# Row-normalised graph layer on one core: the table moves behind the work buffers, a filler stands in front, and six buffers start at multiples of 2048 bytes

## The chip, the cores and the metric

One Trainium2 chip, one core of it. The time is device microseconds of one execution; the kernel before was run three times and the median counts. Each run moves 272.70 MB in from the chip's main memory and 4.19 MB out.

## The reference, cut to what matters

```python
def reference(x, adj, L0_gnn_W):          # x 8192x128, adj 8192x8192, W 128, all float32
    h = adj @ (x * L0_gnn_W)              # 8192x128
    y = x + h
    m = mean(y, axis=-1); v = var(y, axis=-1)
    return (y - m) / sqrt(v + 1e-5)
```

## The kernel before, in words

The big matrix `adj` is cut into 256 tiles of 512 rows of the result by 512 of the summed index. A tile stands in SBUF as 128 partitions by 4 chunks by 512 float32, which is 1 MB, or 8192 bytes in each partition. There are 16 groups (512 rows of the result each) and 16 parts (512 of the summed index each). The first four groups are worked on together, one part after another, and each later group by itself.

For each tile t the work is:

- **SP (SyncE)** issues the load of `raw[t % 8]` (line 164) as soon as tile t-8 has been split. In the first 64 tiles it also loads the parts of `x` into `work` (line 152).
- **ACT (ScalarE)** writes `a_hi`, the tile rounded to the matmul's short float format (line 193). It waits for the load and for TensorE to be done with the tile four before.
- **DVE (VectorE)** writes `a_lo = raw - a_hi` (line 258), the rounding's remainder.
- **PE (TensorE)** runs 12 matmuls of 128 x 128 weights by 512 moving columns into one bank of `sums`: for each of the 4 chunks `x_hi` by `a_hi` (line 362) and `x_lo` by `a_hi` (line 364), then for each chunk `x_hi` by `a_lo` (line 368). The weights are `x_hi` and `x_lo`, 512 bytes in each partition per chunk, loaded anew for each matmul; the moving operand is one chunk of `a_hi` or `a_lo`, 2048 bytes in each partition.

Behind a finished group come: ACT copies its sums to `work[:, 0]` with the weights W as scale (199), PE turns the four 128 x 128 blocks by means of the identity in `consts_sb` (377), DVE adds the rows of x (residual 266, sum 271) and takes statistics (276 to 295), ACT centres and scales (210, 214), SP stores. This is spread over later tiles by the constants `..._AFTER`; only for the last group nothing is left to hide it.

Every engine's order is written out by hand, and semaphores join the engines. There is no planner.

The SBUF tensors are laid one behind the other in the order of lines 86 to 101. The first free byte of a partition is 16512, and each tensor begins at a multiple of 32. Start bytes in each partition, with the remainder by 2048:

| tensor | bytes | start before | remainder | start after | remainder |
|---|---|---|---|---|---|
| filler | 1920 | - | - | 16512 | 128 |
| x_hi | 32768 | 16512 | 128 | 18432 | 0 |
| x_lo | 32768 | 49280 | 128 | 51200 | 0 |
| consts_sb | 516 | 82048 | 128 | 223232 | 0 |
| raw | 65536 | 82592 | 672 | 83968 | 0 |
| a_hi | 32768 | 148128 | 672 | 149504 | 0 |
| a_lo | 32768 | 180896 | 672 | 182272 | 0 |
| work | 8192 | 213664 | 672 | 215040 | 0 |

The nine small tensors of the statistics follow (96 bytes and less).

Of the kernel before, what the change touches and what calls it, by code (L numbers as in the profile page):

```python
# [10 lines left out]
P = 128  # L11
# [5 lines left out]
TOGETHER = 4  # L17
XIN = 4
EPS = 1e-5


TURN_AFTER = 1
# [28 lines left out]
def resnorm_program(nc, x, adj, consts, out):  # L51
# [27 lines left out]
    with ExitStack() as ctx:  # L79
        def sb(name, shape, dt=F32):  # L80
            return ctx.enter_context(nc.sbuf_tensor(name, shape, dt))

        def sem(name):
            return ctx.enter_context(nc.semaphore(name))

        x_hi = sb("x_hi", [P, PARTS * CHUNKS, F], F32R)
        x_lo = sb("x_lo", [P, PARTS * CHUNKS, F], F32R)
        consts_sb = sb("consts_sb", [P, P + 1])
        raw = sb("raw", [P, RAW, CHUNKS, ROWS])
        a_hi = sb("a_hi", [P, SPLIT, CHUNKS, ROWS], F32R)  # L90
        a_lo = sb("a_lo", [P, SPLIT, CHUNKS, ROWS], F32R)

        work = sb("work", [P, XIN, CHUNKS, F])
        stats = sb("stats", [P, BLOCKS, 6])
        moments = sb("moments", [P, BLOCKS, 2])
        var = sb("var", [P, BLOCKS])
# [152 lines left out]
        def _(vec):  # L249
# [28 lines left out]
            def variance(g):  # L278
# [3 lines left out]
                vec.wait_ge(moments_made, (g + 1) * BLOCKS)  # L282
                vec.tensor_scalar(var[:, :], moments[:, :, 1], EPS, None, ALU.add).then_inc(var_made, 1)

# [140 lines left out]
```

## Time and profile before

| what | us |
|---|---|
| median of 3 runs | 747.11 (745.62 to 747.36) |
| the profiled execution, its own time | 746.18 |
| span of its profile, first to last instruction | 744.4 |
| outside the span | 1.78 |
| PE busy | 729.1 (98%) |
| DVE busy | 633.4 (85%) |
| ACT busy | 544.0 (73%) |
| DMA, mean rate over the span | 373 GB/s |

The busy time of PE counts matmuls whose ends are modelled and which overlap, so it says that TensorE hardly ever stood without work, and not how fast it worked. How fast is read from the spacing of the matmuls in the chain of waits.

### The profile page before, as it was taken

Reading aid. Unit: us, or ns where it says so; the run is one execution under the profiler, and the core shown is the slowest. Engines: PE = TensorE matmul, PEld = TensorE weight load, DVE = VectorE, ACT = ScalarE, POOL = GpSimd, SP = SyncE. Lnnn points to the kernel's source line nnn. Section 1 sums busy time; section 2 is a strip of 40 time slices with the busy share of each in tenths; the row PEclk is TensorE's granted clock in tenths of the full one; section 3 lists DMA queues with packets and bytes.
Section 4 is the critical chain, followed back from the end, with each engine's and each line's share of the span. In section 5 each row is a group of like instructions: output and inputs, shape, how many; then the busy total and the mean of one; then the engine's idle time right before and its main releaser. Section 6 shows DMA issues by size and latency. Waiting matters only on the chain.

```text
span 744.4 us, 7909 instructions
## 1 busy us (share of the span) xinstructions
PE 729.1 (98%) x3136; PEld 584.4 (79%) x3136; DVE 633.4 (85%) x537; ACT 544.0 (73%) x437; POOL 0.2 (0%) x4
## 2 busy tenths in 40 slices
PE   5999999999999999999999999999999999999996
PEld 3888888888888888888888888888888888888884
DVE  4888998887998989989889798887879888798894
ACT  5777777676787777787787776877767777677772
POOL 0000000000000000000000000000000000000000
PEclk9999999999999999999999999999999999999999
DMA  8999999999999999999999999999999999999940
GB/s 300 418 420 419 419 418 420 420 417 421 422 402 420 367 367 397 363 381 389 375 372 383 356 375 392 355 390 382 391 372 361 374 385 388 388 357 370 381 166 14
DMA packets 42660, 277.40 MB, mean 373 GB/s; under 512 B 4736, under 2 KB 5632, under 8 KB 9984
## 3 DMA queue, kind: packets, MB, share of 16 engines
q1 hardware_dynamic: 42624, 276.91, 94.1%
q8 instruction: 24, 0.39, 0.2%
q14 instruction: 12, 0.10, 0.0%
HBM read 272.70 MB, written 4.19 MB: 372 GB/s over the span
## 4 chain that ended last, share of the span: by engine, by line
PE 97%; DMA 1%; ACT 0%; SPq 0%; DVE 0%; issue 0%; ACTq 0%; DVEq 0%
PE sums L364 32%; PE sums L362 32%; PE sums L368 32%; DMA raw<-adj_l 1%; PE turned L377 1%; ACT a_hi L193 0%; SPq L160 0%; SPq L159 0%; DVE stats L276 0%; DVE work L271 0%; ACT work L210 0%; ACT work L243 0%; PE turned L399 0%; ACTq L79 0%; ACT work L214 0%
## 5 line engine op out<-in xcount | busy, mean ns | idle before, releaser
L258 DVE TENSOR_TENSOR a_lo<-raw,a_hi 128x2048 fp32r<-128x2048 f32 x255 | 576.7, 2287 | 90.8 <-ACT a_hi L193 90.1
L193 ACT ACTIVATE a_hi<-raw 128x2048 fp32r<-128x2048 f32 x255 | 485.3, 1917 | 151.2 <-PE sums L368 125.7
L362 PE MATMUL sums<-a_hi,x_hi 128*128 128x512 f32 x1020 | 404.4, 396 | 2.1 <-ACT a_hi L193 2.1
L364 PE MATMUL sums<-a_hi,x_lo 128*128 128x512 f32 x1020 | 404.5, 397 | 0.0
L368 PE MATMUL sums<-a_lo,x_hi 128*128 128x512 f32 x1020 | 279.1, 395 | 0.0
L362 PEld LDWEIGHTS sums<-a_hi,x_hi 128*128 128x128 f32 x1020 | 191.7, 188 | 48.5 <-ACT a_hi L193 2.7
L364 PEld LDWEIGHTS sums<-a_hi,x_lo 128*128 128x128 f32 x1020 | 191.9, 188 | 46.6
L368 PEld LDWEIGHTS sums<-a_lo,x_hi 128*128 128x128 f32 x1020 | 191.4, 188 | 47.0
L199 ACT ACTIVATE work<-sums,consts_sb 128x512 f32<-128x512 f32 x15 | 10.2, 680 | 29.0 <-PE sums L368 29.0
L210 ACT ACTIVATE work<-work,moments 128x128 f32<-128x128 f32 x62 | 19.7, 391 | 0.8 <-DVE nrstd L295 0.8
L214 ACT ACTIVATE work<-work,nrstd 128x128 f32<-128x128 f32 x62 | 19.8, 392 | 0.0
L271 DVE TENSOR_TENSOR work<-turned,work 128x256 f32<-128x256 f32 x32 | 12.0, 417 | 7.5 <-PE turned L399 7.5
L276 DVE BATCH_NORM_STATS2 stats<-work 128x6 f32<-128x128 f32 x64 | 15.2, 281 | 0.0
L266 DVE TENSOR_TENSOR work<-x_hi,x_lo 128x512 f32<-128x512 f32 x16 | 10.9, 684 | 0.0
L253 DVE TENSOR_TENSOR x_lo<-work,x_hi 128x512 fp32r<-128x512 f32 x15 | 10.3, 684 | 0.0
L186 ACT ACTIVATE x_hi<-work 128x512 fp32r<-128x512 f32 x15 | 9.2, 614 | 0.0
L383 PE MATMUL sums<-a_hi,x_hi 128*128 128x512 f32 x4 | 3.0, 747 | 6.2 <-ACT a_hi L222 6.2
L377 PEld LDWEIGHTS turned<-consts_sb,work 128*128 128x128 f32 x60 | 7.5, 140 | 2.0
L377 PE MATMUL turned<-consts_sb,work 128*128 128x128 f32 x60 | 9.0, 272 | 0.0
L243 ACT ACTIVATE work<-sums,consts_sb 128x256 f32<-128x256 f32 x2 | 0.8, 470 | 9.2 <-PE sums L368 9.2
L383 PEld LDWEIGHTS sums<-a_hi,x_hi 128*128 128x128 f32 x4 | 1.2, 298 | 7.4 <-ACT a_hi L222 7.3
L303 DVE TENSOR_TENSOR a_lo<-raw,a_hi 128x512 fp32r<-128x512 f32 x4 | 2.8, 692 | 4.5 <-ACT a_hi L222 4.5
(24 smaller groups left out, 38.4 us busy)
## 6 DMA issues: line engine op xcount, KB each, us to landing
raw<-adj_l SPq DMA_DIRECT2D x255, 1024.0 KB, 7.7
work<-x_l SPq DMA_DIRECT2D x15, 256.0 KB, 17.2
out_l<-work SPq DMA_DIRECT2D x15, 256.0 KB, 7.9
raw<-adj_l SPq DMA_DIRECT2D x4, 256.0 KB, 4.6
work<-x_l SPq DMA_DIRECT2D x4, 64.0 KB, 3.4
out_l<-work SPq DMA_DIRECT2D x2, 128.0 KB, 1.7
consts_sb<-consts_l SPq DMA_DIRECT2D x1, 64.5 KB, 19.7
```

The costliest lines, as they stand in the source:

```text
L193: act.activation(a_hi[:, t % SPLIT], raw[:, t % RAW], ACT.Copy).then_inc(hi_made, 1)
L210: act.activation(o_sb[:, b], z[:, b], ACT.Identity, bias=moments[:, b, 0:1], scale=-1.0).then_inc(rows_centred, 1)
L214: act.activation(o_sb[:, b], o_sb[:, b], ACT.Copy, scale=nrstd[:, b:b + 1]).then_inc(rows_made, 1)
L253: vec.tensor_tensor(x_lo[:, cs], work[:, k % XIN], x_hi[:, cs].bitcast(F32), ALU.subtract).then_inc(x_lo_made, 1)
L258: vec.tensor_tensor(a_lo[:, t % SPLIT], raw[:, t % RAW], a_hi[:, t % SPLIT].bitcast(F32), ALU.subtract).then_inc(lo_made, 1)
L266: vec.tensor_tensor(xr, x_hi[:, cs].bitcast(F32), x_lo[:, cs].bitcast(F32), ALU.add).then_inc(residual_made, 1)
L271: vec.tensor_tensor(z[:, bs], turned[:, half, 0:BLOCKS // 2], xr[:, bs], ALU.add).then_inc(z_made, 1)
L276: vec.bn_stats(stats[:, b], z[:, b]).then_inc(stats_made, 1)
L362: pe.matmul(sums[:, bank], x_hi[:, k * CHUNKS + c], a_hi[:, slot, c], start=(k == 0 and c == 0), stop=False)
L364: pe.matmul(sums[:, bank], x_lo[:, k * CHUNKS + c], a_hi[:, slot, c], start=False, stop=False)
L368: mm = pe.matmul(sums[:, bank], x_hi[:, k * CHUNKS + c], a_lo[:, slot, c], start=False, stop=(k == PARTS - 1 and c == CHUNKS - 1))
L377: t = pe.transpose(turned[:, b // (BLOCKS // 2), b % (BLOCKS // 2)], yT[:, b * P:(b + 1) * P], ident)
```

## The change

The table `consts_sb` is allocated behind `work` in place of in front of `raw`, and a tensor of 480 floats that nothing reads or writes is allocated in front of `x_hi`. Nothing else is edited: the instructions, their order, shapes, waits and queues are the same, and only the start bytes differ, as in the table above.

```diff
+TAKEN = 16512
+LINE = 2048
...
+        sb("before_line", [P, (LINE - TAKEN % LINE) // 4])
         x_hi = sb("x_hi", [P, PARTS * CHUNKS, F], F32R)
         x_lo = sb("x_lo", [P, PARTS * CHUNKS, F], F32R)
-        consts_sb = sb("consts_sb", [P, P + 1])
         raw = sb("raw", [P, RAW, CHUNKS, ROWS])
         a_hi = sb("a_hi", [P, SPLIT, CHUNKS, ROWS], F32R)
         a_lo = sb("a_lo", [P, SPLIT, CHUNKS, ROWS], F32R)
 
         work = sb("work", [P, XIN, CHUNKS, F])
+        consts_sb = sb("consts_sb", [P, P + 1])
         stats = sb("stats", [P, BLOCKS, 6])
```

## Rows read from the trace of the kernel before

**Rows 1.** The page, part 4: the chain that ended last, by engine and line.
```profile
PE 97%; DMA 1%; ACT 0%; SPq 0%; DVE 0%; issue 0%; ACTq 0%; DVEq 0%
PE sums L364 32%; PE sums L362 32%; PE sums L368 32%; DMA raw<-adj_l 1%; PE turned L377 1%; ACT a_hi L193 0%; SPq L160 0%; SPq L159 0%; DVE stats L276 0%; DVE work L271 0%; ACT work L210 0%; ACT work L243 0%; PE turned L399 0%; ACTq L79 0%; ACT work L214 0%
```
**Rows 2.** The chain in order of time: start us, us, what.
```profile
4.48 7.84 DMA raw<-adj_l
...
18.09 1.01 PE sums L368 x4
20.96 0.93 PE sums L368 x4
...
476.02 0.93 PE sums L368 x4
...
478.82 0.93 PE sums L368 x4
...
735.76 0.94 PE sums L368 x4
```
**Rows 3.** The chain around one turn, 213 to 221 us.
```profile
215.52 0.44 PE turned L377 x4
```
**Rows 4.** Groups of instructions, shapes apart: busy us, mean ns of one, idle before.
```profile
L258 DVE TENSOR_TENSOR a_lo<-raw,a_hi 128x2048 fp32r<-128x2048 f32 x255 | 576.7, 2287 | 90.8 <-ACT a_hi L193 90.1
L193 ACT ACTIVATE a_hi<-raw 128x2048 fp32r<-128x2048 f32 x255 | 485.3, 1917 | 151.2 <-PE sums L368 125.7 <-DMA raw<-adj_l 25.0
...
L362 PE MATMUL sums<-a_hi,x_hi 128*128 128x512 f32 x1020 | 404.4, 396 | 2.1 <-ACT a_hi L193 2.1
L364 PE MATMUL sums<-a_hi,x_lo 128*128 128x512 f32 x1020 | 404.5, 397 | 0.0
L368 PE MATMUL sums<-a_lo,x_hi 128*128 128x512 f32 x1020 | 279.1, 395 | 0.0
```
**Rows 5.** Weight loads of line 362 in detail: ns min/median/max.
```profile
L362 PEld LDWEIGHTS sums<-a_hi,x_hi x1020: 187/187/329, 14.3 to 734.9; 128*128 128x128 f32 x170
```
**Rows 6.** Timeline of PE, 14.2 to 18.8 us: start, us, what.
```profile
15.32 0.63 PE L362 MATMUL sums<-a_hi,x_hi 128*128 128x512 f32 x1
15.75 0.63 PE L364 MATMUL sums<-a_hi,x_lo 128*128 128x512 f32 x1
...
17.03 0.63 PE L362 MATMUL sums<-a_hi,x_hi 128*128 128x512 f32 x1
```
**Rows 7.** Stretches: us, busy us of PE, PEld, DVE, ACT, POOL, clock, DMA share, GB/s.
```profile
14.00:18.60 4.60, 4.29 (x11) 3.43 (x12) 4.12 (x2) 2.80 (x3) 0.00 (x0) 1.00 1.03 431
18.60:235.00 216.40, 216.40 (x934) 173.89 (x933) 191.24 (x127) 161.94 (x106) 0.00 (x0) 1.00 1.02 418
235.00:735.00 500.00, 500.00 (x2173) 402.25 (x2172) 430.96 (x384) 370.35 (x312) 0.00 (x0) 1.00 0.93 362
```
**Rows 8.** Who waited for whom: us in total, times, longest.
```profile
ACT a_hi L193 <- PE sums L368: 125.7, 148, 1.3
DVE a_lo L258 <- ACT a_hi L193: 90.1, 94, 3.3
ACT a_hi L193 <- DMA raw<-adj_l: 25.0, 29, 1.9
```
**Rows 9.** DVE and ACT operations in detail: ns min/median/max.
```profile
L253 DVE TENSOR_TENSOR x_lo<-work,x_hi x15: 683/684/687, 22.1 to 174.6; 128x512 fp32r<-128x512 f32 x15
...
L266 DVE TENSOR_TENSOR work<-x_hi,x_lo x16: 683/684/685, 182.9 to 729.7; 128x512 f32<-128x512 f32 x16
...
L303 DVE TENSOR_TENSOR a_lo<-raw,a_hi x4: 691/692/693, 5.6 to 10.5; 128x512 fp32r<-128x512 f32 x4
...
L186 ACT ACTIVATE x_hi<-work x15: 610/613/619, 19.8 to 172.2; 128x512 fp32r<-128x512 f32 x15
...
L222 ACT ACTIVATE a_hi<-raw x4: 631/631/637, 4.9 to 9.9; 128x512 fp32r<-128x512 f32 x4
```

## The prediction

> **What bounds the kernel now.** I read the chain of waits on the page first, since only what stands on it can move the end. 97% of the span is PE, and nearly all of that is the three matmul lines 362, 364 and 368 with 32% each [rows 1]. Next I read the same chain in order of time, to see how the 97% is spent. From tile to tile it steps by 478.82 - 476.02 = 2.80 us, and the first full step, at 20.96, is like that one [rows 2]. A tile has 12 matmuls, so they start 2.80 / 12 = 0.2333 us apart. Then the groups of instructions: lines 364 and 368 have no idle time at all before them and line 362 has 2.1 us in the whole run [rows 4]. TensorE is fed without a gap, and the time is a count of matmuls times their spacing.
>
> The span is made of these terms. Until the last four matmuls of tile 1 start: 18.09. To the same place in tile 255: 254 steps of 2.80, which is 711.2, and 15 turns of 0.44, which is 6.6 [rows 2, 3]. From there to the end: 744.4 - 735.76 = 8.64. Together 744.5 against a span of 744.4; the rows' rounding is the rest.
>
> The list of waits and the table by stretches tell what else runs close. ACT waits 125.7 us for TensorE, DVE waits 90.1 us for ACT, and ACT waits 25.0 us for loads [rows 8]. Of these only the 2.1 us reach PE. DVE has work for 431.0 of 500 us in the long stretch, ACT for 370.4 [rows 7]. The loads run at 418 GB/s with the DMA engines full until about 235 us, while they make up the late start and bring x as well; later they bring only what PE uses, 362 GB/s [rows 7].
>
> **The change, part by part.** No instruction, no wait and no queue position is added, removed or moved; the only thing that can change is how long an instruction or a transfer takes at another address. So each kind is priced by itself.
>
> *The filler.* It costs bytes only. No instruction touches it: 0 us.
>
> *DVE and ACT.* The remainders before let two kinds of operation be compared at one shape. Line 253 reads work (remainder 672) and x_hi (128) and takes 684 ns; line 266 reads x_hi and x_lo, both at 128, and takes 684; line 303 has all three operands at 672 and takes 692 [rows 9]. On ACT, 128x512 into x_hi takes 613 ns and into a_hi 631 [rows 9]. If the whole of that difference came from the address, a tile's DVE operation would lose some 8 ns and ACT's some 18. Both are hidden by PE: a tile gives each of them 2.80 us, and DVE, the fuller one, has (500 - 431.0) / 500 = 14% left, about 0.39 us in each tile [rows 7]. If that cover were gone, the 255 tiles would be worth 255 x 8 ns = 2.0 us on DVE and 255 x 18 ns = 4.6 us on ACT. The bounds for the path are 0 and 0. What is not hidden is the end behind the last matmul, 8.64 us of short operations; at 8 to 18 ns for each of about twenty in a row it would be 0.16 to 0.36 us. I take 0.1 us of gain and keep 0 to 0.4.
>
> *The transfers.* They are now full at 418 GB/s and reach 431 in one short stretch [rows 7]. If aligned destinations let them always run at the higher one, the load on the path at the start, 7.84 us [rows 2], shortens by 7.84 x (1 - 418 / 431) = 0.24 us. The rest of the loads have buffers eight tiles deep in front of PE and stay hidden. As bounds I keep 0 and, if all that PE still waits for ACT at line 362 were gone, 2.1 us [rows 4]. I take 0.1, near the lower one, since loads that start one after the other by SP's issue are only partly set by their rate.
>
> *The matmuls.* There are 3 x 1020 = 3060 of them [rows 4], so each ns of spacing is worth 3.06 us, which is 0.41%. This is the one open price. The moving operands go from remainder 672 to 0 and the weights from 128 to 0. What the rows say of it: the weights of the four chunks lie 512 bytes apart, at 128, 640, 1152 and 1664 before the change, and the loads of line 362 take 187 ns at their least and 187 in the middle [rows 5]. Weights at four places in a 2048-byte line thus load alike. The moving operand always stood at 672, so no row shows it elsewhere. Its three lines have means of 396, 397 and 395 ns, within 2 ns of each other, although they pair different tensors [rows 4]. The bounds are therefore set wide. Upward, the spacing could lose its whole excess. In the first stage the matmuls started (17.03 - 15.32) / 4 = 0.4275 us apart [rows 6], which is 512 columns at 1.2 GHz (0.4267) with nothing over, though the table by stretches shows the clock as 1.00 there already [rows 7]. In the main stage the granted clock is 1.00, so 512 columns at 2.4 GHz are 0.2133, and 0.0200 us is over. That 20 ns shows only at the upper level, so it isn't work of the array; it looks like something that feeds it and keeps its own pace. Whether that depends on the start address no row tells. The value I take is 0, since it is nearest to what rows can compare: different weights and tensors, one spacing.
>
> Sum: 746.18 of the profiled execution - 0.1 - 0.1 = 746.0. That execution lies 0.93 below the median of the runs shown, so for the median I set 746.9.
>
> **Rivals.** *A, nothing measurable (the forecast): 746.9.* Spacing stays 0.2333, and only fractions of a us move at both ends. For it: 97% of the chain is matmuls that never wait [rows 1, 4], and their count and shape stay.
>
> *B, faster: the excess of 20 ns comes wholly or partly from moving operands that start off a larger boundary.* For it: the excess is real, and it is not in the array. Against it: a start address adds at most a piece at an operand's edge, and 20 ns are the time of 48 columns out of 512, far more than an edge. B1, 2 ns or less: down to 741. B2, some 5 ns: 747.1 - 15.3 = 731.8. B3, all 20: 747.1 - 61.2 = 685.9, but then a tile takes 2.56 us and its 1.049 MB need 410 GB/s, and with the parts of x in the first 64 tiles 435, above the 418 of [rows 7]; those tiles would take 2.67, so 64 x 0.11 = 7 us come back: about 693.
>
> The Trainium skill (TensorE: Matmul & The Clock Gate, Part 1, "Wait — 56ns, not 53.3ns?") gives back-to-back matmuls of 512 columns a start-to-start of 215.7 ns at the upper level. The trace differs, with 233.3; if the start address were the reason, the sum by that page would be 747.1 - 3060 x 0.0176 = 693.2. The page doesn't say that addresses matter, and its streams need not load new weights each time. Speaking against B, the Trainium skill (SBUF — State Buffer, "SBUF: two separate sides", Door 1) describes lines of 16 bytes as what a read pays for; 672 and 128 are both multiples of 16, so by it the change gives nothing. No run here shows the width of a line.
>
> *C, slower: weights and moving operand now get in each other's way.* The only relative place that changes is that of x_hi, x_lo and the table towards all the rest: raw, a_hi, a_lo and work shift together. So a new conflict must lie in line 362 to 368, where the next weights are read while a chunk streams, and both now start at the same remainder in one chunk of four. It decides once a load takes more than the 233 - 187 = 46 ns that it has to spare [rows 5], or once it holds up the stream itself. One to 1.5 ns of spacing: 750 to 751.7. Five ns: 762. The far bound is the load's longest row, 329 ns [rows 5]: 329 - 187 - 46 = 96 ns, 294 us in all; nothing points there. Against C: the weights' four places read alike before.
>
> *D, the change does not do what it says.* If x_hi didn't start at 18432, the offsets would be others, but the case falls under A, B or C.
>
> **How the numbers follow.** Three runs of this kernel lie 0.23% apart, so 0.3%, or 2.2 us, is about what can be told from no change. A has 0.68. B has 0.21: B1 0.06, B2 0.10, B3 0.05. C has 0.11: the 1 to 1.5 ns case 0.06, more 0.05. So faster by over 0.3% is 0.21, within it 0.68, slower 0.11. A, B1 and the small case of C hold 0.80, and they reach from 741 to 751.5; that is the range. Left out are B2, B3 and the large case of C, 0.20.
>
> **What the profile after would show.** The step from tile to tile in the chain at 2.80 us confirms A; 2.74 would be B2, 2.56 to 2.67 B3, 2.82 the small case of C. The rate of the full stretch above 425 GB/s would show that the transfers gained. Line 193 falling from its mean of 1917 ns by some 18, or line 258 from 2287 by some 8 [rows 4], with the end unmoved, would show that operand addresses matter to ACT or DVE and that PE hides it. What makes the prediction wrong is any change of the matmul spacing by 1 ns or more, and nothing else that I can find.

## The result, and the profile after

The change made the kernel faster: 727.82 us (727.2 to 728.95, 4 runs) against 747.24 before (745.62 to 747.77, 4 runs), a ratio of 0.9746 with a 95% interval of 0.973 to 0.9763. That is 19.4 us, outside the range of 741 to 751.5 and on the side to which the prediction gave 0.21.

The page of the profile after, its first line and the chain by engine and line:

```profile
span 725.4 us, 7909 instructions
...
PE 97%; DMA 1%; ACT 0%; SPq 0%; DVE 0%; issue 0%; ACTq 0%; DVEq 0%
PE sums L367 32%; PE sums L369 32%; PE sums L373 32%; DMA raw<-adj_l 1%; PE turned L382 1%; ACT a_hi L198 0%; SPq L165 0%; SPq L164 0%; DVE stats L281 0%; DVE work L276 0%; ACT work L215 0%; ACT work L248 0%; PE turned L404 0%; ACTq L82 0%; ACT work L219 0%
```

The picture is that of [rows 1]: the same three matmul lines, five lines further down in the file, set the end, and there are as many instructions. So the work didn't move to another engine. The chain of after in order of time shows where the time came from:

```profile
4.47 8.59 DMA raw<-adj_l
...
18.63 0.93 PE sums L373 x4
...
475.02 0.91 PE sums L373 x4
...
477.74 0.91 PE sums L373 x4
...
716.81 0.92 PE sums L373 x4
```

The step from tile to tile is 477.74 - 475.02 = 2.72 us where it was 2.80 [rows 2]: 12 matmuls at 226.7 ns, not 233.3. From tile 1 to tile 255 the chain takes 716.81 - 18.63 = 698.2 against 735.76 - 18.09 = 717.7, which is 19.5 less; 254 steps of 0.08 would be 20.3, and the tiles with a turn give back the rest. The start took 0.5 us longer (18.63) and the end is the same (725.4 - 716.81 = 8.59). The whole gain is in the spacing.

The groups of instructions of after, then the weight loads of line 367 in detail (ns min/median/max), the timeline of PE in the first stage, and two stretches:

```profile
L263 DVE TENSOR_TENSOR a_lo<-raw,a_hi 128x2048 fp32r<-128x2048 f32 x255 | 575.4, 2286 | 72.7 <-ACT a_hi L198 71.6
L198 ACT ACTIVATE a_hi<-raw 128x2048 fp32r<-128x2048 f32 x255 | 483.9, 1916 | 134.6 <-PE sums L373 101.3
L367 PE MATMUL sums<-a_hi,x_hi 128*128 128x512 f32 x1020 | 399.5, 392 | 2.1 <-ACT a_hi L198 2.1
```
```profile
L367 PEld LDWEIGHTS sums<-a_hi,x_hi x1020: 187/188/334, 15.1 to 716.0; 128*128 128x128 f32 x170
```
```profile
16.07 0.63 PE L367 MATMUL sums<-a_hi,x_hi 128*128 128x512 f32 x1
...
17.78 0.62 PE L367 MATMUL sums<-a_hi,x_hi 128*128 128x512 f32 x1
```
```profile
18.60:235.00 216.40, 216.40 (x960) 179.19 (x959) 196.53 (x129) 167.31 (x117) 0.00 (x0) 1.00 1.01 425
235.00:720.00 485.00, 483.43 (x2158) 399.70 (x2156) 426.23 (x386) 365.00 (x304) 0.00 (x0) 1.00 0.93 370
```

Three things are to be seen. DVE and ACT take what they took [rows 4]: 2286 ns for 2287, and 1916 for 1917. A weight load lasts 187 to 188 ns as before [rows 5], though the matmuls are closer together: here the reported duration of a load doesn't show what it costs the stream. And in the first stage, before the spacing halves, four matmuls take 17.78 - 16.07 = 1.71 us, 0.4275 each, to the digit what they took before [rows 6]. That is 512 columns at 1.2 GHz, the lower of the two clock levels, although the table by stretches has 1.00 for the first stage before too [rows 7], so there the level is read from the spacing. The gain shows only at the upper level (granted clock 1.00 in the two stretches here).

### The profile page after: what moved, and what is told of

It reads as the page before. It is cut to its first block, busy times and chain, and to the rows that moved or that the text cites. A ratio compares the mean times of both kernels' runs of the same rounds, so it can differ in the third digit from the quotient of the medians.

```text
span 725.4 us, 7909 instructions
## 1 busy us (share of the span) xinstructions
PE 709.2 (98%) x3136; PEld 585.3 (81%) x3136; DVE 632.3 (87%) x537; ACT 542.6 (75%) x437; POOL 0.2 (0%) x4
## 4 chain that ended last, share of the span: by engine, by line
PE 97%; DMA 1%; ACT 0%; SPq 0%; DVE 0%; issue 0%; ACTq 0%; DVEq 0%
PE sums L367 32%; PE sums L369 32%; PE sums L373 32%; DMA raw<-adj_l 1%; PE turned L382 1%; ACT a_hi L198 0%; SPq L165 0%; SPq L164 0%; DVE stats L281 0%; DVE work L276 0%; ACT work L215 0%; ACT work L248 0%; PE turned L404 0%; ACTq L82 0%; ACT work L219 0%
## 5 line engine op out<-in xcount | busy, mean ns | idle before, releaser
L263 DVE TENSOR_TENSOR a_lo<-raw,a_hi 128x2048 fp32r<-128x2048 f32 x255 | 575.4, 2286 | 72.7 <-ACT a_hi L198 71.6
L198 ACT ACTIVATE a_hi<-raw 128x2048 fp32r<-128x2048 f32 x255 | 483.9, 1916 | 134.6 <-PE sums L373 101.3
L367 PE MATMUL sums<-a_hi,x_hi 128*128 128x512 f32 x1020 | 399.5, 392 | 2.1 <-ACT a_hi L198 2.1
L369 PE MATMUL sums<-a_hi,x_lo 128*128 128x512 f32 x1020 | 397.8, 390 | 0.0
L373 PE MATMUL sums<-a_lo,x_hi 128*128 128x512 f32 x1020 | 272.7, 389 | 0.0
L388 PE MATMUL sums<-a_hi,x_hi 128*128 128x512 f32 x4 | 2.8, 710 | 7.1 <-ACT a_hi L227 7.1
## 6 DMA issues: line engine op xcount, KB each, us to landing
consts_sb<-consts_l SPq DMA_DIRECT2D x1, 64.5 KB, 19.4
```

What stands on the lines that cost most here:

```text
L198: act.activation(a_hi[:, t % SPLIT], raw[:, t % RAW], ACT.Copy).then_inc(hi_made, 1)
L263: vec.tensor_tensor(a_lo[:, t % SPLIT], raw[:, t % RAW], a_hi[:, t % SPLIT].bitcast(F32), ALU.subtract).then_inc(lo_made, 1)
L367: pe.matmul(sums[:, bank], x_hi[:, k * CHUNKS + c], a_hi[:, slot, c], start=(k == 0 and c == 0), stop=False)
L369: pe.matmul(sums[:, bank], x_lo[:, k * CHUNKS + c], a_hi[:, slot, c], start=False, stop=False)
L373: mm = pe.matmul(sums[:, bank], x_hi[:, k * CHUNKS + c], a_lo[:, slot, c], start=False, stop=(k == PARTS - 1 and c == CHUNKS - 1))
```

## The experiments

A word on the addresses: what is called distance below is the start of the weights minus the start of the moving operand, taken by 256 bytes. Chunks of weights lie 512 bytes apart and chunks of a_hi and a_lo 2048, so all matmuls of a line have one distance. Before, it is 128 - 672 = -544, which is 224; after, it is 0. Steps given to the ns are worked out from the starts of the matmuls in the trace: from the first matmul of a tile to the first of the next, as means over tiles without a turn. The rows shown are rounded to 10 ns and mark the last four matmuls of a tile. Where every tile is alike the two ways agree; where the distance changes from tile to tile they can differ by some 10 ns.

### One operand moved: e1, e2, e3, e4

The edit of e1 on the kernel before, and of e2 on the changed one:

```diff
+        sb("step", [P, 8])
         raw = sb("raw", [P, RAW, CHUNKS, ROWS])
```

The edit of e3, on the changed kernel:

```diff
-        sb("before_line", [P, (LINE - TAKEN % LINE) // 4])
+        sb("before_line", [P, (LINE - TAKEN % LINE) // 4 + 8])
...
+        sb("rest", [P, 504])
         raw = sb("raw", [P, RAW, CHUNKS, ROWS])
```

The edit of e4, on the changed kernel:

```diff
+        sb("step", [P, 8])
         a_lo = sb("a_lo", [P, SPLIT, CHUNKS, ROWS], F32R)
+        sb("rest", [P, 504])
         work = sb("work", [P, XIN, CHUNKS, F])
```

Expected of e1: 

> The order of before, with 32 unused bytes behind the table: raw, a_hi, a_lo and work go from remainder 672 to 704 by 2048, which is a multiple of 64 but not of 128; x_hi, x_lo and the table stay at 128. Block theory (a moving operand is fetched in blocks of 64 bytes, and one that starts off a block touches 33 in place of 32, at 6.67 ns each): the step per tile is 2.72 us and the time 727.8. Large boundary (128 bytes or more is needed): 2.80 and 747.2. Weights theory (the move of x_hi and x_lo from 128 to 0 is what counted): 2.80 and 747.2. Pair theory (weights and moving must share a remainder by 2048): 2.80 and 747.2. If the transfers need destinations at 256, the full stretch stays at 418 GB/s; if 64 is enough, 425.

Expected of e2: 

> The order of after, with 32 unused bytes in front of raw: x_hi and x_lo stay at 0, and raw, a_hi, a_lo, work and the table lie at remainder 32 by 2048. Block theory and large boundary: 2.80 us a tile, 747.2, and the full stretch at 418 GB/s. Weights theory: 2.72 and 727.8. Pair theory: 2.80.

Expected of e3: 

> The order of after, with x_hi and x_lo 32 bytes further (remainder 32, off every multiple of 64) and everything from raw on at multiples of 2048. Block theory for the moving operand alone: 2.72 us a tile and 727.8. If the weights are read through the same path and pay for a ninth block too: 2.80 and 747.2. Weights theory and pair theory: 2.80 and 747.2.

Expected of e4: 

> The order of after, with only a_lo at remainder 32 and all else at 0. Block theory: 8 matmuls of a tile at 226.7 ns and 4 at 233.3, so 2.747 us a tile and 727.8 + 255 x 0.0267 = 734.6. Weights theory: 727.8. If one operand off the boundary spoils the whole tile's stream: 747.2.

Measured: e1 734.14 us (ratio to before 0.9824, 0.9805 to 0.9843), e2 747.05 (0.9998, 0.9989 to 1.0008), e3 747.15 (1.0004, 0.9993 to 1.0015), e4 743.47 (0.9948, 0.9933 to 0.9963). The chain of each, in this order, by the last four matmuls of successive tiles:

```profile
477.16 0.92 PE sums L369 x4
479.90 0.92 PE sums L369 x4
482.65 0.92 PE sums L369 x4
```
```profile
477.38 0.93 PE sums L374 x4
480.18 0.93 PE sums L374 x4
```
```profile
476.99 0.93 PE sums L374 x4
479.79 0.93 PE sums L374 x4
```
```profile
477.15 0.94 PE sums L375 x4
479.94 0.94 PE sums L375 x4
```

The steps are 2.747, 2.80, 2.80 and 2.787 us. No theory had all of it. The third run is the telling one: there only the weights are off, every moving operand lies at a multiple of 2048, and the whole gain is gone. With the second, where only the moving side is off, it is gone too. Either operand can spoil it, and before, where neither lies at a multiple of 2048, costs no more. The first gives a value in between that no boundary of 64 bytes explains, and the fourth is dearer than the sum of 8 good and 4 bad matmuls (2.747). The block theory fell here. A new one took its place: what counts is how far apart the two operands lie.

### Absolute or relative: f1

```diff
-        sb("before_line", [P, (LINE - TAKEN % LINE) // 4])
+        sb("before_line", [P, (LINE - TAKEN % LINE) // 4 + 8])
```

Expected: 

> The order of after with the filler 32 bytes longer: every buffer lies at remainder 32 by 2048, so weights and moving operands still share their remainder. Absolute theory (an operand off a 64-byte boundary costs 6.67 ns a matmul, weights or moving alike, and not twice, since before and the last two runs stood at 2.80): 2.80 us a tile, 747.2. Relative theory (what counts is the distance from the weights to the moving operand by some power of two): 2.72 us a tile, 727.8.

Measured: 726.81 us, ratio 0.9734 (0.9717 to 0.975). The chain:

```profile
477.13 0.91 PE sums L373 x4
479.85 0.91 PE sums L373 x4
```

2.72 us, with every buffer 32 bytes off every larger boundary. The multiples of 2048 aren't needed, nor any other: the distance is what counts. The boundary theory, which is rival B of the prediction, is refuted by this run alone for every boundary over 32 bytes; one of 32 bytes or less was already met before the change, where every buffer started at a multiple of 32.

### The price of each distance: f2, f3, f4, h1

f3 pads the parts of x_hi and x_lo on the changed kernel, and h1 does so with 4 in place of 16; the class Parts only picks the chunks of a part:

```diff
-        x_hi = sb("x_hi", [P, PARTS * CHUNKS, F], F32R)
+        x_hi = Parts(sb("x_hi", [P, PARTS, CHUNKS * F + 16], F32R))
```

f2 pads the slots of a_hi and a_lo, and f4 does so with 4 in place of 16:

```diff
-        a_hi = sb("a_hi", [P, SPLIT, CHUNKS, ROWS], F32R)
+        a_hi = sb("a_hi", [P, SPLIT, CHUNKS * ROWS + 16], F32R)
+        a_hi = a_hi[:, :, 0:CHUNKS * ROWS].rearrange("p s (c r) -> p s c r", c=CHUNKS)
```

Expected of f2: 

> The order of after, with 64 unused bytes behind each of the four slots of a_hi and a_lo: the moving operands of tile t lie at remainder 64 x (t modulo 4), that is 0, 64, 128 and 192, the weights at 0. The steps of four tiles in a row read the price of each. If 64 bytes is all that counts: 2.72 for each of the four, 727.8. If 128 counts too, as the 2.747 of the first run hints (its moving operands lay at 64 by 128): 2.72, 2.747, 2.72, 2.747 and 731. If the distance by a larger power of two counts, four different steps.

Expected of f3: 

> The order of after, with 64 unused bytes behind each part of x_hi and x_lo: the weights of part k lie at remainder 64 x k, from 0 to 960, the moving operands at 0. In the groups from the fifth on, 16 tiles in a row read the price of 16 distances. If 64 bytes is all that counts: 2.72 for all. If 128 counts: 2.72 and 2.747 in turn. If some distance avoids the excess wholly, one of the 16 steps is below 2.72, down to 12 x 0.2133 = 2.56.

Expected of f4: 

> The order of after, with 16 unused bytes behind each of the four slots of a_hi and a_lo: moving operands at remainders 0, 16, 32 and 48. Block of 64 bytes: 2.72, 2.80, 2.80, 2.80 us, mean 2.78, so 727.8 + 255 x 0.06 = 743. Block of 32 bytes: 2.72, 2.80, 2.72, 2.80. If the price grows with the distance from the boundary: four different steps.

Expected of h1: 

> The order of after, with 16 unused bytes behind each part of x_hi and x_lo: the weights of part k lie 16 x k bytes from the moving operand's remainder, 0 to 240, the whole turn of 256. In the groups from the fifth on, 16 tiles in a row read the whole curve. Distance theory: 2.73 at 0, 2.80, 2.79 and 2.75 at 64, 128 and 192 as in the scan by 64. If 64-byte blocks are all that counts between, the values stay flat within a block or jump to one value off it; if a distance between the blocks avoids the collisions, its step is below 2.72.

One run each: f2 740.38, f3 738.55, f4 743.54 and h1 742.21 us. In f3 the weights move by 64 bytes from part to part. Its chain, parts 3 to 8 of one group (a tile ends where its four last matmuls do, so its step is start and length of this row minus those of the row above):

```profile
471.25 0.92 PE sums L389 x4
474.00 0.91 PE sums L389 x4
476.77 0.93 PE sums L389 x4
479.56 0.94 PE sums L389 x4
482.32 0.92 PE sums L389 x4
485.07 0.91 PE sums L389 x4
```

Part 4 ends at 474.91, 2.74 after part 3; part 5 at 477.70, 2.79; part 6 at 480.50, 2.80; part 7 at 483.24, 2.74; part 8 at 485.98, 2.74. Over all groups the steps are 2.731 for parts 4, 8 and 12, 2.797 for 5, 9 and 13, 2.792 for 6, 10 and 14, and 2.753 for 7, 11 and 15, each within 1 ns (from first matmul to first matmul, so part 7 reads 2.753 here and 2.74 in the rows). The pattern repeats every four parts, so the period is 256 bytes: distance 0 is cheapest, then 192, and 64 and 128 cost nearly the whole 2.80. e1 had 128 - 704 = -576, which is 192, and 2.747: the in-between value finds its place.

f2 moves the other operand. Its chain, from slot 1 to slot 1, that is distances 192, 128, 64, 0 and 192:

```profile
466.94 0.92 PE sums L377 x4
469.72 0.93 PE sums L377 x4
472.51 0.93 PE sums L377 x4
475.28 0.91 PE sums L377 x4
478.04 0.92 PE sums L377 x4
```

By the ends of the rows the steps are 2.78, 2.80, 2.75 and 2.77; over all tiles 2.763 at 192, 2.795 at 128, 2.796 at 64 and 2.742 at 0. Within 11 ns the same four prices come out, whichever operand is moved.

h1 takes the turn of 256 bytes in steps of 16. Its chain, from part 12 to part 0 of the next group (distances 192, 208, 224, 240, 0):

```profile
498.61 0.92 PE sums L389 x4
501.40 0.93 PE sums L389 x4
504.20 0.93 PE sums L389 x4
506.96 0.91 PE sums L389 x4
509.68 0.91 PE sums L389 x4
```

208 and 224 cost 2.80 each, 240 costs 2.74 and 0 costs 2.72. Over all groups distances 0, 16 and 240 stand at 2.725, 2.728 and 2.740, 176 and 192 at 2.755 and 2.752, and the other eleven between 2.780 and 2.813. None lies below distance 0. f4, which moves the moving operand by 16 bytes, gave no plateau: 2.765, 2.777, 2.805 and 2.793 at distances 0, 240, 224 and 208. So 240 costs 2.777 in f4 and 2.740 in h1.

The starts of single matmuls show why the prices of mixed kernels lie a little off. After a change of distance the spacing needs some matmuls to settle. In f3 the matmuls of a tile at 0 follow one another after 236, 228, 233, 231 and 226 ns at first and then go on with 227, 227 and 226 in turn, as those of the changed kernel do all the time; a tile at 192 settles at 229, 232 and 226 in turn, as e1 does. The eight matmuls of e4 on a_hi, all at distance 0, take 241, 224, 231, 236, 228, 233, 230 and 227: the last five are those of f3 within 1 ns, so the spacing has just settled when a_lo comes and upsets it again. That is why e4 is dearer than its sum. In h1 the tiles at 16 and at 240 run at 227, 227 and 226 once settled, so there they are as good as 0. In f4 the tile at 240 keeps a pattern of 230, 228, 234 and 235 to its end. So in steps of 16 the distance alone doesn't set the spacing; whether the tile before or the operand that was moved makes the difference was not tried, and neither was 240 in a kernel of its own.

### Each part of the change alone: g1, g2

g1, on the changed kernel:

```diff
-        sb("before_line", [P, (LINE - TAKEN % LINE) // 4])
         x_hi = sb("x_hi", [P, PARTS * CHUNKS, F], F32R)
```

g2, on the kernel before:

```diff
+        sb("before_line", [P, 480])
         x_hi = sb("x_hi", [P, PARTS * CHUNKS, F], F32R)
```

Expected of g1: 

> One part of the change alone: the table behind the work buffers, no filler. Every buffer from x_hi to work then lies at remainder 128 by 2048, so the distance from moving operand to weights is 0. Distance theory (what counts is weights minus moving operand by 256 bytes, since the 16 parts repeated every 256): 2.72 us a tile and 727.3, the whole gain without the multiples of 2048. Boundary theory (starts at multiples of 256 or more are needed): 2.747 or more, 734 or more.

Expected of g2: 

> The other part alone: the filler in front, the table where it was. x_hi, x_lo and the table lie at 0 by 2048, raw, a_hi, a_lo and work at 544, so the distance stays -544, which is 224 by 256, as before. Distance theory: 2.80 us a tile, 747.0, no gain at all. Boundary theory: weights gain their multiple of 2048, so something below 747 if theirs counts.

Measured: g1 727.36 us (0.9734, 0.972 to 0.9749), g2 747.62 (0.9999, 0.9989 to 1.0009). The chains of g1 and of g2:

```profile
477.66 0.91 PE sums L372 x4
480.38 0.91 PE sums L372 x4
```
```profile
477.90 0.93 PE sums L369 x4
480.70 0.93 PE sums L369 x4
```

Moving the table is the whole gain, 2.72 us a tile, and the filler gives nothing, 2.80. The distance theory had both to within 0.1%. In the kernel before, the 516 bytes of the table, which take up 544, stood between weights and moving operands and set their distance to 224.

### What stays over, and whether a mixture is better: g3, h2, g4, h3

All four are edits of the changed kernel. In the parts but the first and the last, g3 cuts the weights and the rows of `sums` to half, so that only 64 of the 128 features are summed (shown for line 367); h2 cuts the columns instead and leaves the others out:

```diff
+                m = P if k in (0, PARTS - 1) else P // 2
-                    pe.matmul(sums[:, bank], x_hi[:, k * CHUNKS + c], a_hi[:, slot, c],
+                    pe.matmul(sums[0:m, bank], x_hi[:, k * CHUNKS + c, 0:m], a_hi[:, slot, c],
```
```diff
+                n = ROWS if k in (0, PARTS - 1) else ROWS - 8 * k
-                    pe.matmul(sums[:, bank], x_hi[:, k * CHUNKS + c], a_hi[:, slot, c],
+                    pe.matmul(sums[:, bank, 0:n], x_hi[:, k * CHUNKS + c], a_hi[:, slot, c, 0:n],
```

g4 has x_hi as in f3 and x_lo as below; h3 has both x_hi and x_lo as below, and a_lo as in f2:

```diff
+        x_lo = Parts(sb("x_lo", [P, 4, 4 * CHUNKS * F + 16], F32R), 4)
```

Expected of g3: 

> The order of after, with the weights of parts 1 to 14 cut to their first 64 columns (256 bytes in place of 512 in each partition); the matmuls then sum only the first 64 of the 128 features for these parts, which leaves work out, with the same 512 moving columns and the same tiles. If the excess over 213.3 ns is the reading of weights beside the stream, it falls with their bytes: 13.3 to about 6.7 ns, 12 x 0.220 = 2.64 us a tile in parts 1 to 14. If it is a fixed cost of starting a matmul: 2.72 stays.

Expected of h2: 

> The order of after at distance 0, with the matmuls of part k (1 to 14) cut to their first 512 - 8 x k columns, which leaves work out; k from 1 to 14 gives 504 to 400 columns in one run. If the 13.3 ns are a fixed price of each matmul: a tile takes 12 x (columns / 2.4 + 13.3 ns), 2.68 us at 504 and 2.16 at 400, in a straight line. If they go by columns (1 in 16): 12 x columns / 2.4 x 1.0625, 2.68 and 2.125. If the weights' reading collides with the stream at some lengths and not at others: not a straight line, and some lengths near 12 x columns / 2.4 alone (2.52 at 504).

Expected of g4: 

> The order of after, with the weights x_hi of part k at 64 x (k modulo 4) and x_lo at 64 x (k divided by 4, rounded down) by 256, the moving operands at 0. In the groups from the fifth on, 16 tiles in a row read all 16 pairs. Distance theory, each matmul by its own weights: equal pairs cost as in the scan of parts (2.73, 2.80, 2.79, 2.75 for 0, 64, 128, 192) and mixed ones lie between. If the two weights' distance from each other counts too, some mixed pair could be below 2.72, down to 2.56, and that would be a better version; else 0 and 0 is the best.

Expected of h3: 

> The order of after, with x_hi and x_lo of part k at 64 x (k divided by 4, rounded down) by 256, a_hi at 0 and a_lo at 64 x (k modulo 4): in the groups from the fifth on, 16 tiles in a row read all pairs of the two distances. If each matmul costs by its own distance, the tile with both distances 0 (part 0) is the lowest with 2.72 to 2.74 and none is below it. If the streams of a_hi and a_lo hand a state over to each other, as the 2.787 of the run with only a_lo moved suggests (2.747 was expected from a sum), some other pair could be below 2.72 and would make a better version.

One run each: g3 737.45 us, h2 676.13, g4 740.22, h3 741.48. The chain of g3 in parts with half the weights, and of h2 for parts 11 to 13 (424, 416 and 408 columns):

```profile
476.77 0.92 PE sums L374 x4
479.53 0.92 PE sums L374 x4
```
```profile
455.05 0.77 PE sums L374 x4
457.31 0.75 PE sums L374 x4
459.54 0.74 PE sums L374 x4
```

Half the weights made it slower, 2.76 us a tile for 2.72; neither a fixed price nor one by bytes does that. In h2 part 12 ends at 458.06, 2.24 after part 11, and part 13 at 460.28, 2.22 later. Over all groups a tile takes 2.680 us at 496 columns, 2.324 at 424, 2.245 at 416 and 2.217 at 408. Per matmul and beyond columns at 2.4 GHz that is 16.7, 17.0, 13.7 and 14.8 ns: not a straight line. Each matmul seems to pay some 13.3 ns in any case, and what comes on top depends on how its lengths and places fall. No tile had less than 13.3 ns a matmul beyond its columns.

The pairs found no better version. In g4 the lowest of 16 is x_hi and x_lo both at 0 (2.738), the highest 2.798; in h3 again both distances 0 (2.743), the highest 2.801. So nothing that was tried is better than distance 0 for all, and f1, g1 and the changed kernel have the same step of 2.720.

## Why the prediction was wrong

**The reading of the kernel was right.** PE's matmul count times spacing makes the time, no other engine came near the path, and the prediction named the spacing as the one open price and the only thing that could make it wrong. It was that.

**The step that failed is the value for the matmuls: "The value I take is 0, since it is nearest to what rows can compare."** The spacing fell by 6.7 ns; 3.06 us per ns makes 20.4, and the chain shows 19.5. The comparison behind the 0 was blind. The four places of the weights lie 512 bytes apart [rows 5], and the price has a period of 256 bytes, so all four are the same place to it; and it compared the loads' own durations, which stayed the same when the spacing fell. The near-equal means of the three lines [rows 4] were blind too: all three had the distance 224.

**The mechanism of rival B was wrong, though its middle case (731.8) was near.** It had a boundary that the moving operands should start on. e3 and f1 refute it from both sides: with the moving operands at multiples of 2048 the gain was lost, and with everything 32 bytes off it was kept. So what of B came near came near by luck. The argument held against B, that a start address adds at most a piece at an operand's edge, rested on no row, and it doesn't fit what start addresses did here: the 6.7 ns are the time of 16 columns.

**Rival C had the right quantity and one sign only.** It said that the only relative place that changes is that of the weights towards the rest, and then priced only a loss. The rows of before gave no reason to think that the old distance was the good one; the excess of 20 ns, absent at the lower clock level [rows 6], left room for the contrary. A third of it was the distance. The 46 ns that C gave a load to spare were no guide: the loads keep their 187 to 188 ns, and the spacing changes all the same.

**The rules of the Trainium skill.** The Trainium skill (TensorE: Matmul & The Clock Gate, Part 2, "Step-by-step: what each phase is for") says that loading the next weights does not steal read bandwidth from the running matmul, since there are two read ports. The runs speak against weights and stream being without effect on each other: moving nothing but the weights by 32 bytes (e3) cost 80 ns in each tile. Whether it is read bandwidth that they share, no run shows. The lines of 16 bytes by which the Trainium skill (SBUF — State Buffer, "SBUF: two separate sides", Door 1) has a read pay, and which the prediction held against B, don't decide either: places whole such lines apart cost 2.72 and 2.80 us a tile. The start-to-start of 215.7 ns that the prediction quoted from the Trainium skill (TensorE: Matmul & The Clock Gate, Part 1, "Wait — 56ns, not 53.3ns?") was not reached at 512 columns in any run; 226.7 is the best of a tile.

**DVE, ACT and the filler** were priced at 0 on the path and are. The 18 ns between ACT's two kinds [rows 9] are no matter of addresses: with all these buffers at remainder 0 the two kinds take 612 and 629, and line 198 kept its mean. **The transfers** were given 0.1 us; the chain's first load took 8.59 us for 7.84. From 20 to 220 us the rates were 419 GB/s before, 425 after, 417 in e3 and 419 in e4, though raw lay at a multiple of 2048 in the last three. f1 and g1, with raw at 32 and at 128, had 418 and 419 and were as fast as the changed kernel. So the rate doesn't follow the address, and it isn't where the gain came from.

**What is shown and what is argued.** Shown: the spacing depends on the distance of weights and moving operand, with a period of 256 bytes, and the difference is there at the upper clock level and absent in the few matmuls at the lower one; no distance tried is better than 0, and the change works because the table no longer stands between the two. Argued: that the reads of the next weights and of the running stream meet in the same part of the memory. It fits the period, both operands' part in it and the lower level, where each matmul has about twice the time; no run watched the reads themselves. Left open: the 13.3 ns that stay, the odd prices of cut lengths, why the spacing takes some matmuls to settle, and what sets it besides the distance in steps of 16.

## What to carry to other kernels

Where TensorE is the bound with new weights for each matmul of float32 data in this format, work out the start of the weights minus that of the moving operand by 256 bytes, and try to make it 0; here a small table allocated between the two buffers was enough to spoil it, and moving it cost nothing. Compare the spacing of matmuls in the chain with columns divided by the clock, and treat an excess that is absent at the lower clock level as something to search for, not as a given. Before rows are used to say that places don't matter, see whether the places that they compare differ by less than the period in question.

## What the runs showed of the hardware that was not expected

The spacing of matmuls depends on how far apart the two operands of one engine start: 226.7 ns a matmul at distance 0, 228.9 at 192 and 233.3 at 32 and 224, when a kernel holds one distance throughout. Fewer weights can cost more (64 columns 230.0 ns, 128 columns 226.7). A mixture can cost more than the sum of its parts, since the spacing takes some matmuls to settle after a change: with only a_lo off, 2.787 us a tile for an expected 2.747. And the durations of the weight loads, 187 to 188 ns, show none of it.
